# Projection copies ahead of the second slot's exponential and masked scores in a decoder layer

**Profiler page.** One profiled execution on the slowest core, in us unless ns is written; L12 is line 12 of the kernel. 1 busy time (PEld: TensorE's weight loads), 2 busy tenths in 40 slices (PEclk: granted clock), 3 DMA queues, 4 the chain that ended last, 5 costly groups with the idle time before them and its releaser, 6 DMA issues. The chain is left out here.

```text
span 928.3 us, 19297 instructions
## 1 busy us (share of the span) xinstructions
PE 811.8 (87%) x7771; PEld 680.7 (73%) x7771; DVE 569.2 (61%) x1090; ACT 554.5 (60%) x945; POOL 70.9 (8%) x84
## 2 busy tenths in 40 slices
PE   4955689997999899989998999999999989986885
PEld 3534478786878787878787878787878777875673
DVE  3685475654665566556665665666566645675576
ACT  2604157765576767666767676767676756664343
POOL 1021000000000000000000000000000000015563
PEclk8975789998999999999999999999999999998899
DMA  6009575865676767676666667676757575464051
GB/s 181 14 0 268 139 159 156 170 164 115 159 161 162 161 160 157 166 155 163 149 173 147 179 138 184 134 177 139 187 135 177 138 174 100 101 151 132 20 160 40
DMA packets 70279, 133.34 MB, mean 144 GB/s; under 512 B 24112, under 2 KB 53464, under 8 KB 70104
## 3 DMA queue, kind: packets, MB, share of 16 engines
q1 hardware_dynamic: 66016, 123.39, 56.0%
q0 software_dynamic: 2048, 7.34, 2.9%
q10 hardware_dynamic: 2128, 1.38, 0.5%
HBM read 52.59 MB, written 5.57 MB: 63 GB/s over the span
## 5 line engine op out<-in xcount | busy, mean ns | idle before, releaser
L1296 ACT ACTIVATE probsT<-ps_T 125x448 f32<-125x448 f32 x376 | 191.4, 544 | 156.0 <-PE ps_T L1168 155.6
L1398 DVE CUSTOM_DVE_ANT_0 scores<-ps_scores,mask_sb 112x1500 f32<-112x1500 f32 x128 | 219.7, 1717 | 72.3 <-PE ps_scores L1146 65.0
L1168 PE MATMUL ps_T<-ident,scores 112*128 112x112 f32 (+1 forms) x1536 | 194.7, 263 | 19.3 <-ACT probsT L1296 18.2
L1168 PEld LDWEIGHTS ps_T<-ident,scores 112*128 112x128 f32 (+1 forms) x1536 | 172.6, 146 | 46.7 <-ACT probsT L1296 27.5
L1284 ACT ACTIVATE scores<-scores,shift 112x1500 f32<-112x1500 f32 x128 | 197.3, 1542 | 2.8 <-DVE shift L1398 2.1
L1126 PE MATMUL ps_proj<-room,wkvT 128*128 128x500 f32 x576 | 160.9, 417 | 4.5 <-DVE room L1381 3.3
L1134 PE MATMUL ps_proj<-wkvT,room 128*125 128x256 f32 x1152 | 158.7, 288 | 5.2 <-DVE v_sb L1376 5.1
L1134 PEld LDWEIGHTS ps_proj<-wkvT,room 128*125 128x125 f32 x1152 | 145.4, 188 | 14.0 <-DVE v_sb L1376 5.3
L1385 DVE SCALAR_TENSOR_TENSOR room<-ps_proj,xbk,room 128x500 fp32r<-128x500 f32 x96 | 70.8, 738 | 113.8 <-ACT room L1279 113.7
L1126 PEld LDWEIGHTS ps_proj<-room,wkvT 128*128 128x128 f32 x576 | 105.9, 197 | 26.9 <-issue 5.3
L1146 PE MATMUL ps_scores<-k_stack,q_stack 96*112 96x500 f32 x384 | 118.2, 417 | 5.8 <-DVE shift L1398 5.8
(11 more groups left out here) (257 smaller groups left out, 580.7 us busy)
## 6 DMA issues: line engine op xcount, KB each, us to landing
k_stack<-room SPq DMA_DIRECT2D x384, 187.5 KB, 4.1
ctx_rows<-in_ctx SPq DMA_DIRECT2D x48, 500.0 KB
mask_sb<-in_mask_BxSxS_ff SPq DMA_DIRECT2D x32, 328.1 KB
q_stack<-q_hi SPq DMA_DIRECT2D x32, 112.0 KB, 5.5
q_hi<-k_stack SPq DMA_DIRECT2D x4, 448.0 KB, 3.8
q_lo<-k_stack SPq DMA_DIRECT2D x4, 448.0 KB, 4.0
q_stack<-q_lo SPq DMA_DIRECT2D x16, 112.0 KB, 5.4
x_sb<-in_x SPq DMA_DIRECT2D x1, 896.0 KB, 6.9
```

Source lines behind the costliest of these rows:

```text
L1168: last = nc.tensor.transpose(ps_T[0:wide, (TB * t + k) % 2, j * PN:(j + 1) * PN], scores[:, t % 2, key:key + wide], keep["ident"][0:PN, 0:PN])
L1296: nc.scalar.activation(probsT[:, t % 2, k * TC:(k + 1) * TC], ps_T[0:LT, (TB * t + k) % 2, 0:TC * PN].rearrange("p (j n) -> p j n", j=TC), ...
L1398: nc.vector.tensor_tensor_reduce(out=split(scores[:, t % 2], NC), in0=ps_scores[0:PN, :, 0:LC], in1=split(mask_sb[:, a], NC), scale=-1.0, ...
```

**Starting point.**

| | before |
|---|---|
| time, median of 3 | 927.45 us (926.19 to 928.22) |
| profiled execution, its own time | 930.04 us |
| its span | 928.3 us |
| PE busy | 811.8 us (87%) |
| DVE busy | 569.2 us (61%) |
| ACT busy | 554.5 us (60%) |
| mean granted TensorE clock | 0.944 |
| L1398 masked scores, DVE | x128, 1717 ns each |
| L1284 exponentials, ACT | x128, 1542 ns each |
| L1279 high part of K, ACT | x96, 674 ns each |
| L1385 low part of K, DVE | x96, 738 ns each |

**Computes.**

```python
q = _w8a8_linear(x, wq, bq).reshape(B, N, H, D).transpose(0, 2, 1, 3)
k = (cond @ wk.T + bk).reshape(B, L, H, D).transpose(0, 2, 1, 3)
v = (cond @ wv.T + bv).reshape(B, L, H, D).transpose(0, 2, 1, 3)
scores = jnp.einsum('bhnd,bhld->bhnl', q, k) * inv_sqrt_d + mask[:, None]
attn = jax.nn.softmax(scores, axis=-1)
o = jnp.einsum('bhnl,bhld->bhnd', attn, v)
o = o.transpose(0, 2, 1, 3).reshape(B, N, C)
return _w8a8_linear(o, wo, bo)
```

**Change tried.** In the second slot of each duo, ACT copies the high parts of the slot's units before the exponential of pair t + 2 of the duo's first pair (`2 * d`), and DVE does the low parts and V copies before the masked scores of the pair after it. PE's order stays as it was, and so does the work of every instruction. UNITS lists what the slots hold.

```diff
@@ scalar engine, batch
                         units_hi(d, 0)
                         probs_out(2 * d + 1)
+                        units_hi(d, 1)
                         next_exponentials(2 * d)
-                        units_hi(d, 1)
                         next_exponentials(2 * d + 1)
                         units_hi(d, 2)
@@ vector engine, batch
                         probs_out(2 * d + 1)
+                        units_rest(d, 1)
                         next_scores(2 * d + 1)
-                        units_rest(d, 1)
                         if d == 1 and former and former[-1] is AT_R:
```

**Estimate beforehand.** The prediction took the kernel as bound in a ring of PE, ACT and DVE, not one engine's busy time. Its terms, 43 and 30 us, gave 73 us, to 1000; less slack, 990 us, range 962 to 1008.

**Outcome.** New time over old: 1.084, so slower.

| | before | after |
|---|---|---|
| median (lowest to highest), 10 runs each | 926.10 us (918.29 to 934.36) | 1001.42 us (999.46 to 1011.26) |
| ratio after / before | | 1.084 (95% interval 1.080 to 1.088) |
| profiled execution, its span | 928.3 us | 998.0 us |
| PE / DVE / ACT busy | 811.8 / 569.2 / 554.5 us | 841.5 / 564.2 / 558.9 us |
| mean granted TensorE clock | 0.944 | 0.922 |

The change makes the kernel 8% slower. DVE and ACT are busy for as long as before to within 1%; PE does the same work in 29.7 us more, at a lower mean clock.

A forecast was written before the change was run, and what follows sets the result against it.

The forecast's parts named there:

- bare sum: Whole kernel: 43 us over 7 batches with R units plus 30 us over 8 without, together 73 us, to 1000.
- The path in a K duo: K duos: scores start 2.9 us later, the third unit's copies follow late; R unit stalls 2.1 us, without R units 0.9.
- The X duo: X duo: X(2,0) saves 1.2 us, but scores behind two subtractions make the second exponential and X(2,1) about 1.3 us late.
- The V duo: V duo: ACT has no copy there; DVE alone waits for PE, about 0.6 us.
- Slack should take back some: Whole kernel: slack that was not followed should take some back from 1000, so 990 us.
- The way to the other side: X duos: late exponentials vanish in the next duo's slack, 1.2 us saved 15 times, 909 us; faster given 0.06.

**Why the prediction held in its total, and where it missed.**

PE's units below are steps of the projection for the next batch: X transposes the context, K and V make keys and values, R, in 7 of 15 batches, projects finished tokens, and X(2,1) is the last X unit. A batch is processed in four duos of head pairs: one with X units, two with K units and one with V units.

The main cause of the 8% is DVE's half of the change: the masked scores, whose inputs are there, are queued behind a copy whose input PE and ACT have yet to make. With DVE's swap alone the kernel took 1043.3 us (+12.9%), with ACT's alone 934.4 us (+1.1%), with both 1001.4 us (+8.4%). In the trace it is one number: ACT's idle time ahead of exponentials, waiting for masked scores, was 2.1 us before, 72.3 us after, 141.0 us with DVE's swap alone and 2.6 us with ACT's alone. In one K duo the scores started 2.75 us later against PE's unit than before. From there the delay goes round: late exponential, late copy of the third slot's unit, late PSUM bank, PE idle. Of the 70 us by which the profiled execution grew, about 22 came back when PE was kept busy in its longest pause: they are the cost of a lower TensorE clock.

**The time.** Forecast 990 us, with 962 to 1008 around it, and a bare sum of 1000; measured 1001.4 us. That the bare sum met the result is luck: by the stretches of the traces it had some 29 us too little for the X duos and some 15 too much for the K and V duos, and it left out 11.8 us of long waits that only the kernel before has and 6.8 us by which the last phase grew shorter. The forecast of 990 us took 10 us off for slack without having followed any.

**The path in a K duo (PE's unit, ACT's copy, DVE's copy, scores, second exponential, third copy, PE's R unit): right.** It was forecast to cost 2.1 us with R units; the two K duos grew by 1.82 and 1.79 us, and the load of the R unit's weights waited 2.15 us where it had waited 0.33. Without R units 0.9 us was forecast, and the K duos grew by about 0.37 us each (the second varies by over 1 us between batches): PE does its transposes and scores first there, which hides more than I allowed. With both swaps in the K duos alone the kernel took 959.5 us (+4.1%), four falls of TensorE's clock in K duos among it.

**The X duo: this is the step that failed, by its size.** The prediction put it at 1.3 us in every batch: the masked scores come behind two subtractions on DVE, the second exponential is late by that, and X(2,1) with it. That part was well sized (X(2,1) starts 1.08 us later). What it left out is what the pause does to PE: after waiting 2.76 us for X(2,1), PE ran at a granted clock of 0.50 (1.2 GHz) for some 3.4 us in a batch without R units and 6.8 us in one with them. From X(2,1) to the next K unit took 7.02 us against 4.00 with R units, and 3.88 against 2.27 without. So the X duo cost 4.1 and 2.7 us. The trace of the kernel before had shown this already: PE stood idle for 4.60 and 4.22 us in two batches, and the granted clock behind it was 0.50 for 6.8 us each time. That the pause is the reason was shown by filling it: with 11 matmuls of no use in the gap, which end before the bank comes free, the stretch went back to 4.00 and 2.26 us and the kernel to 978.5 us (+6.2% instead of +8.4%). It gave back about 22 us between the profiled executions and not the whole 32 (7 times 3.0 and 7 times 1.6; the first batch had no fall). In five batches with R units the clock then fell in a K duo instead, at 1.4 to 1.6 us each, which is most of the difference. With 20 such matmuls, 4.57 us and so longer than the gap, the clock held in the X duos too, but the unit behind them came 1.49 us later and the kernel took 996.1 us.

The Trainium skill's page "TensorE: Matmul & The Clock Gate", in "What's actually happening", says of the clock that "the default state is throttled, and activity releases the throttle". The windows agree: 0.98 over a stretch with the pause in it, then 0.50 with PE busy throughout, then 0.95. The same page's list of terms prices low clock at its duration times the missing share of the clock; by that, an estimate, (1 - 0.922) x 998.0 = 78 us in the changed kernel and (1 - 0.942) x 975.9 = 57 us with the gap filled by 11 matmuls, 21 us less. The trace agrees: the span fell by 22.1 us.

**The V duo: right in kind, too large.** Forecast 0.6 us, from DVE alone, which has to wait for PE's unit; measured 0.27 with R units and 0.47 without.

**"Slack should take back some": it named no place, and what came back was no slack of the duos.** None was left in the X and K duos of batches with R units. What came back was elsewhere, by chance as far as the prediction goes. In the profiled execution of the kernel before, ACT waited 5.80 and 5.40 us for transfers of the K stack in two batches, which took 50.0 us each instead of the mean 44.1 of their kind; these are the two pauses of PE with the low clock behind them. After the change no batch of that kind took over 48.5. That is 11.8 us in all. And the last phase, from the last batch's output copy to the end, went from 75.7 to 68.9 us. The account from the traces: over the 14 batches from the first to the fifteenth, 6 with R units at +7.92 us and 8 without at +3.85 us (with the two long ones counted at 44.1) are 78.3 us, less 11.8 is 66.5 us; the start came 1.7 us earlier, the last two batches cost 11.8 us more and the last phase 6.8 less: 69.8 us, against 69.7 between the spans. Why the last phase is shorter was not tried.

**The way to the other side (PE's 1.2 us ahead of X(2,0) as a net gain, 909 us): it did not come.** The gain is real, X(2,0) starts without a wait, and it is lost one unit later, where PE waits 2.76 us instead of 0.20. With both swaps in the X duo alone the kernel took 952.9 us (+3.2%).

**What to carry to other kernels.**

Before an operation is moved ahead of another on an engine that works in order, ask whether its input is already there, and what then stands behind it. A copy that still waits for PE, put ahead of work whose inputs are complete, makes that work wait too; here 1.7 us of scores started 2.75 us later and the delay went round three engines back to PE. Price such a delay also by what the pause does to TensorE's clock: read the granted clock behind the longest pauses already in the trace, and add the difference in speed of the work that follows.

**What was not expected of the hardware.**

- A pause of 2.8 us in a stage that had held a clock of 1.00 was enough for the granted clock to fall to 0.50 in 14 of 15 X duos. It is not strict: in one X duo of the changed kernel, the first, it did not fall. Of the K duos' pauses of 1.9 us in batches with R units none of 14 was followed by a fall in that kernel, and one of 14 with both swaps in the K duos alone.
- A clock that is held up in one place can fall in another: with the X duo's gap filled, it fell in a K duo in five of seven batches with R units, behind the same pauses of 1.9 us that had not been followed by a fall.
- A 128x64 float32 matmul with 128x128 weights was recorded as two passes; 22 passes took 2.56 us and 40 took 4.57 us, about 0.115 us each at full clock.
- Slowing one duo shortened another: with the X duo alone slowed, ACT's waits for the K stack's transfer fell from 33.2 to 15.4 us, and the last duo of batches without R units from over 12 to about 11.1 us.
